# One table for the adds of both mixtures, with a computed wait between neighbours, and one slice per batch in attention

### Which function is being tuned?

```python
def mixture(x):                                  # x: 4096 x 256
    rn = (x - mean) * rsqrt(var + 1e-5) * ln_gamma + ln_beta
    probs = softmax(rn @ gate_w.T)               # 8 experts
    rw, sel = top_k(probs, 2)
    comb = sum(one_hot(sel, 8) * rw[..., None], axis=1)
    h = gelu(einsum('nc,efc->enf', x, w1))       # F = 512
    y = einsum('enf,ecf->enc', h, w2)
    return einsum('enc,ne->nc', y, comb)

x = x + 0.5 * mixture(layernorm(x))
x = x + attention(layernorm(x), Wq, Wk, Wv, Wo)  # 16 heads, d_k 16, d_v 64, causal
x = x + 0.5 * mixture(layernorm(x))
```

### What was edited?

The first mixture gets one table, which starts as the input; the table of zeros, its store, the second load of each batch in attention and the four adds that merged the slices go. With one table, the wait ahead of the add of tile j is read from a row of numbers `landed`. GpSimd lays out, and VectorE corrects, what the neighbour's semaphore must show: the landing of tile j - 1 where j - 1 is an expert's last tile or an unused one, and otherwise 16 less, which is the landing of tile j - 3. From j = 3 on GpSimd loads that number from SBUF into a register for each tile and waits on the register. For j = 1 and 2 it waits for the neighbour as before.

```diff
--- before.py
+++ after.py
@@ -187,6 +187,7 @@
         self.staged = [sb(f"staged{i}", [P, 1024], F32) for i in range(STAGED)]
         self.woff = sb("woff", [P, NS], I32)
         self.ids = sb("ids", [P, NS], I32)
+        self.landed = sb("landed", [P, NS], I32)
         self.expert_of = sb("expert_of", [P, NS, E], F32)
         self.scale = sb("row_scale", [P, NS], F32)
         te = [P, NT, E]
@@ -223,6 +224,7 @@
             self.slot = sb("slot", [P, NT * TOPK], F32)
             self.lane = sb("lane", [P, NT * TOPK], F32)
             self.past = sb("past", [P, NS, E], BF16)
+            self.same = sb("same", [P, NS], F32)
             self.wsel = sb("wsel", [P, NS], F32)
             free = [x[:].rearrange("p a b -> p (a b)").bitcast(F16) for x in self.xf]
             n = HOT_T * TOPK
@@ -283,6 +285,7 @@
         self.hot_used = sem("hot_used")
         self.ids_done = sem("ids_done")
         self.ids_ready = sem("ids_ready")
+        self.landed_counted = sem("landed_counted")
         self.gathered = [sem(f"gathered{i}") for i in range(XG)]
         self.xg_used = sem("xg_used")
         self.xt_hi = sem("xt_hi")
@@ -384,6 +387,8 @@
                 pool.tensor_tensor(w[1][:, cut], m.staged[n % STAGED][:], w[0][:, cut].bitcast(F32), ALU.subtract)\
                     .then_inc(self.lo_done, 1)
 
+        pool.iota(m.landed[:], pattern=[[16, NS // 2], [0, 2]], base=16, channel_multiplier=0)\
+            .then_inc(self.landed_counted, 1)
         done = 0
         for q in range(c.QUARTERS):
             low_parts(range(done, self.EARLY[q]))
@@ -413,8 +418,12 @@
 
             if j == 0:
                 pool.wait_ge(self.sum_started, self.starts)
+            elif len(self.sums) == 1 and j < 3:
+                pool.wait_ge(self.added[1 - j % 2], 16 * ((j - 1) // 2 + 1))
             elif len(self.sums) == 1:
-                pool.wait_ge(self.added[1 - j % 2], 16 * ((j - 1) // 2 + 1))
+                landed = pool.value_load(m.landed[0:1, j - 1:j], min_val=16, max_val=16 * (NS // 2))
+                pool.wait_ge(self.added[1 - j % 2], landed)
+                pool.sem_inc(c.waited, 1)
             elif j > 1:
                 pool.wait_ge(self.added[j % 2], 16 * (j // 2))
             pool.wait_ge(self.y_ready, j + 1)
@@ -538,6 +547,11 @@
         do(dve.tensor_tensor(m.past[:], c.slot_iota[:, 0:NS].unsqueeze(2).to_broadcast(ne),
                              m.endt[:].unsqueeze(1).to_broadcast(ne), ALU.is_ge))
         do(dve.tensor_reduce(m.wsel[:], m.past[:], AX.X, ALU.add))
+        do(dve.scalar_tensor_tensor(out=m.same[:, 0:NS - 1], in0=m.wsel[:, 0:NS - 1], scalar=float(E - 1),
+                                    in1=m.wsel[:, 1:NS], op0=ALU.min, op1=ALU.is_equal))
+        dve.wait_ge(self.landed_counted, 1)
+        do(dve.scalar_tensor_tensor(out=m.landed[:, 0:NS - 1], in0=m.same[:, 0:NS - 1], scalar=-16.0,
+                                    in1=m.landed[:, 0:NS - 1], op0=ALU.mult, op1=ALU.add))
         do(dve.tensor_scalar(m.woff[:], m.wsel[:], float(E - 1), float(WE), ALU.min, ALU.mult))
         do(dve.tensor_scalar(m.wsel[:], m.wsel[:], float(E - 1), float(-E), ALU.min, ALU.add))
         do(dve.tensor_tensor(m.expert_of[:], c.e_iota[:].unsqueeze(1).to_broadcast(ne),
@@ -851,7 +865,6 @@
         self.k = sb("k_rows", [P, SLOTS, T], F32R)
         self.stats = sb("a_stats", [P, TB, 6], F32)
         self.mv = sb("a_mv", [P, 2, TB], F32)
-        self.x_odd = sb("x_odd", [P, TB, C], F32)
         self.var = sb("a_var", [P, TB], F32)
         self.rstd = sb("a_rstd", [P, TB], F32)
         self.xt = parts("xnt", [P, KC, T])
@@ -896,8 +909,6 @@
         self.w_lo = sem("w_lo")
         self.const = sem("const")
         self.x_in = sem("x_in")
-        self.x_odd_in = sem("x_odd_in")
-        self.x_whole = sem("x_whole")
         self.stats_done = sem("stats_done")
         self.mv_done = sem("mv_done")
         self.var_ready = sem("var_ready")
@@ -1031,15 +1042,8 @@
         def walk(b, order):
             for n, (kind, *a) in numbered(order):
                 if kind == "load":
-                    if not isinstance(b, int) or b >= 0:
-                        sp.wait_ge(self.x_in, 16 * (b + 1))
-                        sp.sem_inc(self.c.waited, 1)
-                        sp.wait_ge(self.x_whole, TB * (b + 1))
-                        sp.sem_inc(self.c.waited, 1)
-                    even, odd = [d[bass.ds(TB * P * b + TB * P, TB * P), :].rearrange("(t p) c -> p t c", p=P)
-                                 for d in self.x_d]
-                    sp.dma_start(self.c.x[:, bass.ds(TB * b + TB, TB), :], even).then_inc(self.x_in, 16)
-                    sp.dma_start(m.x_odd[:], odd).then_inc(self.x_odd_in, 16)
+                    rows = self.x_d[0][bass.ds(TB * P * b + TB * P, TB * P), :].rearrange("(t p) c -> p t c", p=P)
+                    sp.dma_start(self.c.x[:, bass.ds(TB * b + TB, TB), :], rows).then_inc(self.x_in, 16)
                 elif kind == "qk":
                     _, w, t = a
                     if w == 0 and t == 0 and (not isinstance(b, int) or b >= 0):
@@ -1128,12 +1132,6 @@
                     self.dve_weights(dve, range(W_CHUNKS))
                 elif kind == "moments":
                     dve.wait_ge(self.x_in, 16 * (b + 2))
-                    dve.wait_ge(self.x_odd_in, 16 * (b + 2))
-                    dve.sem_inc(self.c.waited, 1)
-                    for i in range(TB):
-                        dve.tensor_tensor(row(b, TB + i), row(b, TB + i), m.x_odd[:, i, :], ALU.add)\
-                           .then_inc(self.x_whole, 1)
-                    dve.wait_ge(self.x_whole, TB * (b + 2))
                     dve.sem_inc(self.c.waited, 1)
                     for i in range(TB):
                         dve.bn_stats(m.stats[:, i, :], row(b, TB + i)).then_inc(self.stats_done, 1)
@@ -1330,7 +1328,7 @@
             moe_memory = MoeMemory(nc, scope)
         with ExitStack() as scope:
             attention_memory = AttentionMemory(nc, scope)
-        first = Moe(core, moe_memory, "moe1", [nc.dram_tensor(f"x_after_first{i}", [ROWS, C], F32, kind="Internal") for i in range(2)])
+        first = Moe(core, moe_memory, "moe1", [nc.dram_tensor(f"x_after_first{i}", [ROWS, C], F32, kind="Internal") for i in range(1)])
         attention = Attention(core, attention_memory, first)
         second = Moe(core, moe_memory, "moe2", [out])
         block = ctx.enter_context(nc.Block())
```

### What did one profiled run look like?

One profiled execution on the slowest core, in us unless ns is written; L12 is line 12 of the kernel. 1 busy time (PEld: TensorE's weight loads), 2 busy tenths in 40 slices (PEclk: granted clock), 3 DMA queues, 4 the chain that ended last, 5 costly groups with the idle time before them and its releaser, 6 DMA issues.

```text
span 1634.4 us, 29857 instructions
## 1 busy us (share of the span) xinstructions
PE 1338.2 (82%) x8722; PEld 1084.1 (66%) x8723; DVE 1011.1 (62%) x2597; ACT 729.2 (45%) x1870; POOL 481.9 (29%) x359
## 2 busy tenths in 40 slices
PE   3639999992589889898988989889966369999995
PEld 3628888881367667676666767667645358777775
DVE  7554444443188877777787788777857644444442
ACT  3333333332266555555655556556624243333331
POOL 7516777762000000000000000000008336666664
PEclk9999999996599999999999999999995579999998
DMA  8474444444526125070431607033016524443443
GB/s 282 141 228 66 73 76 73 75 72 106 124 57 144 38 79 103 22 158 0 118 62 56 124 0 163 16 95 60 1 46 195 161 55 66 65 65 65 65 65 46
DMA packets 103713, 143.20 MB, mean 88 GB/s; under 512 B 17520, under 2 KB 69360, under 8 KB 103664
## 3 DMA queue, kind: packets, MB, share of 16 engines
q1 hardware_dynamic: 71408, 87.46, 21.5%
q0 software_dynamic: 27648, 38.36, 14.7%
q10 hardware_dynamic: 4608, 16.78, 3.3%
HBM read 76.62 MB, written 65.94 MB: 87 GB/s over the span
## 4 chain that ended last, share of the span: by engine, by line
PE 64%; DVE 14%; ACT 8%; issue 7%; DMA 5%; POOL 2%; SPq 0%; DVEq 0%; POOLq 0%; ACTq 0%; PEldq 0%
PE psum L73 14%; PE psum L75 11%; PE psum L74 11%; PE psum L1279 7%; PE psum L1267 6%; PE psum L656 4%; ACT p_turned L1093 4%; PE psum L1216 3%; PE psum L583 2%; ACT p_rows L1083 2%; PE psum L650 2%; PE psum L576 2%; DVE negmax L1168 2%; DVE p_rows L1181 1%; DMA out_rows<-y,ids 1%
## 5 line engine op out<-in xcount | busy, mean ns | idle before, releaser
L1083 ACT ACTIVATE p_rows<-psum,negmax 128x512 f32<-128x512 f32 (+3 forms) x512 | 261.6, 537 | 80.2 <-DVE negmax L1168 80.2
L1168 DVE TENSOR_REDUCE negmax<-psum 128x1 f32<-128x512 f32 (+3 forms) x512 | 209.6, 483 | 64.0 <-PE psum L1220 63.5
L680 ACT ACTIVATE h<-psum 128x512 f32<-128x512 f32 x144 | 86.0, 597 | 352.2 <-PE psum L75 352.2
L984 POOL TENSOR_TENSOR a_rstd<-a_var,minus_half 128x4 f32<-128x4 f32 x8 | 8.1, 1012 | 652.8 <-DVE a_var L1145 652.8
L706 DVE TENSOR_TENSOR xt_lo<-psum,xt_hi 128x256 fp32r<-128x256 f32 x144 | 61.2, 425 | 222.2 <-ACT xt_hi L684 222.2
L408 POOL DMA_INDIRECT xg<-moe_xf,ids x144 | 142.0, 986 | 123.6 <-DVE ids L562 67.6
L73 PE MATMUL psum<-w_hi,ht_lo 128*128 x576 | 173.7, 302 | 0.5 <-issue 0.2
L1267 PE MATMUL psum<-ident,p_rows 128*128 128x128 f32 x1280 | 162.6, 275 | 11.0 <-ACT p_rows L1083 7.9
L1181 DVE TENSOR_SCALAR p_rows<-p_rows,factor 128x128 f32<-128x128 f32 (+3 forms) x512 | 163.2, 383 | 4.5
L1267 PEld LDWEIGHTS psum<-ident,p_rows 128*128 128x128 f32 x1280 | 146.7, 142 | 23.2 <-ACT p_rows L1083 11.3
L74 PE MATMUL psum<-w_lo,ht_hi 128*128 x576 | 160.7, 279 | 0.0
(11 more groups left out here) (162 smaller groups left out, 2978.3 us busy)
## 6 DMA issues: line engine op xcount, KB each, us to landing
staged<-in_w ACTq DMA_DIRECT2D x32, 512.0 KB, 3.7
q_rows<-q_rows_d SPq DMA_DIRECT2D x64, 192.0 KB, 8.5
k_rows<-k_rows_d SPq DMA_DIRECT2D x64, 192.0 KB, 9.1
moe_xf<-xf SPq DMA_DIRECT2D x16, 512.0 KB, 4.1
q_rows_d<-xn_or_qk SPq DMA_DIRECT2D x24, 256.0 KB
k_rows_d<-xn_or_qk SPq DMA_DIRECT2D x24, 256.0 KB
x_rows<-in_x SPq DMA_DIRECT2D x4, 1024.0 KB, 14.1
x_after_first<-x_rows SPq DMA_DIRECT2D x4, 1024.0 KB, 8.8
```

What stands on the lines that cost most here:

```text
L1083: last = act.activation(m.rows_of(h)[:, IN_ROWS[i]:IN_ROWS[i] + (i + 1) * P], s[:, AT_QUERY[i]:AT_QUERY[i] + (i + 1) * P], ACT.Exp, bias=m ...
L1168: dve.tensor_reduce(m.negmax[:, i, h % GH:h % GH + 1], s[:, AT_QUERY[i]:AT_QUERY[i] + (i + 1) * P], AX.X, ALU.max, negate=True).then_inc(s ...
```

### What were the times without the change?

| | |
|---|---|
| time, median of 3 | 1644.14 us (1643.49 to 1644.17) |
| profiled execution | 1636.22 us, span 1634.4 us |
| adds of the first mixture, first to last start | 126.2 to 378.2 us |
| start of attention's first load | 392.7 us |
| adds of the second mixture, first to last start | 1337.4 to 1628.3 us |
| busy over the span | PE 1338.2 us (82%), DVE 1011.1 (62%), ACT 729.2 (45%), POOL 481.9 (29%) |
| 180 to 260 us, first mixture | PE busy 79.51 of 80.00 us, POOL 57.12 |
| 560 to 1260 us, mostly attention | PE busy 605.39 of 700.00 us, DVE 536.29 |
| 1330 to 1640 us, second mixture | PE busy 269.66 us, POOL 180.59 |

### What was expected?

It took the second mixture to be bound by adds waiting for the neighbour's landing, the first nearly by TensorE. Terms 36 - 3 + 2 + 9 = 44 us faster, taken as 42: 1602 us, range 1592 to 1634.

### Faster or slower?

The edit saved 2.5% of the run time.

The changed kernel takes 1599.96 us (median of 4, 1598.07 to 1602.52) against 1643.82 us before. The medians differ by 43.9 us. The ratio of the means is 0.9745, 95% interval 0.9712 to 0.9779: faster by 2.5%, about 42 us. The spans of the profiled executions differ by less, 1634.4 - 1600.8 = 33.6 us: that of before, at 1636.22 us, was among the quickest of its kernel, whose other runs took from 1635.66 to 1651.0 us, and that of the change, at 1602.52 us, was the slowest of its four.

A forecast was written before the change was run, and what follows sets the result against it.

The forecast's parts named there:

- the second mixture falls to the first one's pace: Second mixture's adds: without most neighbour waits, from 290.9 to 252.0 us, 39 us gained, less about 3 for tail waits.
- the forecast's 3.55: First mixture before the change: 252.0 us of adds, 3.55 us a tile, the pace the second should reach.
- the register load is hidden: GpSimd's loop in both mixtures: a load of about half a microsecond per tile, mostly running under the gather's 0.99 us.
- The slower outcome named beforehand: Both mixtures: load, register wait and assertion add 0.9 us a tile in series; about 1675 us; slower had chance 0.10.
- the waits at an expert's end cost little: Both mixtures: neighbour waits stay only at an expert's end and in unused tail tiles, about 3 us each.
- the tail: Unused tiles ending each mixture, where neighbour waits stay; second mixture's waits there put at about 3 us.
- attention gains 9 us: Attention: four adds dropped ahead of each batch's moments; 3 us for the first batch, 1 or so for each of seven.
- the zeros ahead of the first mixture cost about 2 us: Ahead of the first mixture: losing the 4 MB of zeros is worth perhaps 2 us.

### Why was the prediction right?

The main cause is the wait for the neighbour's landing in the second mixture. Before, every add of that mixture but the first started only after the add ahead of it had landed, so a tile took as long as an add takes from its start to its landing (3.8 us) and 0.3 us more to the next add: 4.10 us. GpSimd in that mixture, in the trace of before; the gather fits inside the wait:

```profile
1452.12 1.60 POOL L421 DMA_INDIRECT out_rows<-y,ids  x1 [1.24 <-DMA out_rows<-y,ids]
1454.03 0.98 POOL L408 DMA_INDIRECT xg<-moe_xf,ids  x1 [0.30 <-issue]
1456.19 1.59 POOL L421 DMA_INDIRECT out_rows<-y,ids  x1 [1.18 <-DMA out_rows<-y,ids]
```

With the wait kept only where the expert changes and in the unused tiles at the end, a tile takes what TensorE takes, up to the last five. The adds of the second mixture went from 290.9 to 259.1 us in the traces, 31.8 of the span's 33.6 us. With this alone added to the kernel before, it took 1614.64 us against 1644.64; with this alone taken out of the changed kernel, 1632.6 against 1599.96. The forecast of 1602 us, in a range of 1592 to 1634, was met by 1599.96.

**That the second mixture falls to the first one's pace: right.** Up to the 67th add it takes (1573.2 - 1335.6) / 66 = 3.60 us a tile after the change, and (1608.2 - 1337.4) / 66 = 4.10 before. The first mixture took (362.9 - 126.2) / 66 = 3.59 before; the forecast's 3.55 was for the whole of it, with its quicker last adds. TensorE in that stretch of the second mixture, before and after:

```profile
1337.40:1608.20 270.80, 252.66 (x1605) 215.19 (x1604) 118.14 (x333) 91.35 (x201) 170.28 (x132) 1.00 0.40 65
...
1335.60:1573.20 237.60, 235.78 (x1584) 209.72 (x1583) 111.84 (x330) 90.00 (x198) 169.99 (x132) 1.00 0.46 74
```

After the change it is busy 235.78 of 237.60 us at the full granted clock: the mixture is now bound by TensorE.

**That the register load is hidden: right, and it decided the sign.** The slower outcome named beforehand was a load that stood end to end with the gather and the add, in a loop of GpSimd taken as 3.28 us at its tightest (the trace of before also has 3.20). The trace shows that it doesn't stand so. GpSimd's register load and its increment after the wait, with first and last start between 205 and 226 us, and two adds of its timeline:

```profile
L424 POOLq TENSOR_LOAD <-landed x6: 284/288/294, 207.4 to 225.6; - x6
...
L426 POOLq EVENT_SEMAPHORE  x5: 17/17/17, 207.9 to 222.4; - x5
...
207.10 1.59 POOL L430 DMA_INDIRECT x_after_first<-y,ids  x1 [0.37 <-DVE expert_of L716]
210.65 1.59 POOL L430 DMA_INDIRECT x_after_first<-y,ids  x1 [0.67 <-DVE expert_of L716]
```

The number for the add at 210.65 was loaded at 207.4 and its wait was over by 207.9, while GpSimd worked on the add of 207.10. The queue runs ahead of the engine when the wait is already met. Three loads in place of one left the pace where it was: 3.18 us from add to add, and 1603.65 us in all, 3.7 us above the median of the changed kernel with runs that overlap. The Trainium skill, "Advanced Engine Details and Errata", section "Engine Queue Depths", gives GpSimd a queue 8 deep; the trace shows this queue ahead by an add and a gather, and no run here shows its limit. The Trainium skill, "DMA: Bandwidth & Descriptors", section "Latency and other measured facts", puts a floor of about 600 ns under `tensor_load`, without saying from which memory; the trace disagrees for this load from SBUF, with 288 ns, or 0.46 us with its register operations and assertion.

**That the waits at an expert's end cost little: right inside, too small at the tail.** A waited add comes some 4.6 us after its neighbour, 1.0 us more than the mixture's 3.60, and GpSimd makes it up at 3.2 us a tile; TensorE stood idle for 1.8 us in the 66 tiles of the rows above. At the end there is nothing left to hide behind. The last five tiles are unused, and their adds wait each time: from the 67th to the last add the first mixture takes 384.2 - 361.9 = 22.3 us, where it took 378.2 - 362.9 = 15.3 before. In the trace of before two of those adds start 1.89 us apart and so overlap:

```profile
373.01 1.55 POOL L421 DMA_INDIRECT x_after_first<-y,ids  x1 [1.69 <-DVE y L717]
374.90 1.55 POOL L421 DMA_INDIRECT x_after_first<-y,ids  x1 [0.34 <-issue]
```

That is 7 of the 8 us that the first mixture lost; the forecast had 3 for the whole loss. In the second mixture the last five adds were chained before as well, so it lost only 1.3 us there (21.5 against 20.1), but it ended 259.1 - 252.0 = 7.1 us above the first mixture's time before, not 3 above as forecast. The term that was mis-sized is the tail, by some 4 to 5 us in each mixture. Two things were missed: that two tables let the last adds of the first mixture overlap, and that 0.82 us pass from a landing to the next add behind the register wait, rather than the 0.27 of a constant wait. With constant waits in the last five adds the two mixtures took 257.8 and 257.6 us instead of 260.0 and 259.1.

**That attention gains 9 us: near in sum, by other amounts.** Expected were 3 us for the first batch and 1 us or so for each of seven, which adds up to 10 rather than the 9 of the sum. From the last add of the first mixture to the first batch's `a_rstd`, the reciprocal of the standard deviation, it is 405.35 - 384.24 = 21.11 us where it was 404.05 - 378.17 = 25.88: 4.8 us gained. The starts of that instruction for the third to fifth batches, of the changed kernel:

```profile
558.92 1.01 POOL L995 TENSOR_TENSOR a_rstd<-a_var,minus_half 128x4 f32<-128x4 f32 x1 [92.94 <-DVE a_var L1143]
654.60 1.01 POOL L995 TENSOR_TENSOR a_rstd<-a_var,minus_half 128x4 f32<-128x4 f32 x1 [94.67 <-DVE a_var L1143]
750.23 1.01 POOL L995 TENSOR_TENSOR a_rstd<-a_var,minus_half 128x4 f32<-128x4 f32 x1 [94.63 <-DVE a_var L1143]
```

A batch takes 95.7 us; before, the same starts were at 556.42, 653.69 and 750.95, 97.3 apart. The whole 1.6 us of the four adds and the gap behind them was on the path, in six of the seven steps between batches. The seventh, from the second batch to the third, grew by 2.8 us (93.94 against 91.13), with the granted clock of 480 to 500 us at 0.74 where it was 0.91 before. That goes with the clock and not with the code: with the second mixture's waits put back, the same attention code took 90.96 us for this step, at 0.91. Another 3.7 us were lost between the last batch's `a_rstd` and the second mixture's first add, 298.3 us against 294.6, of which 1.7 lie ahead of the second mixture's first load of weights and the rest behind it. It is no fixed price of the change either: with constant waits in the last five adds, and the same code in this stretch, it took 295.2 us. From 160 to 170 us after that `a_rstd` the granted clock was 0.83 in the changed kernel and 1.00 in the other two, which bears on the 1.7; the rest stays open. Of some 14 us gained, about 8 are left in this pair of traces.

**That the zeros ahead of the first mixture cost about 2 us: not contradicted.** The first add came 2.0 us sooner; with the second mixture's waits put back and the rest of the change kept it came 1.1 us sooner, and with constant waits in the last five adds 0.9, so the term is 1 to 2 us.

**That the total came out so close is in part luck.** The errors of the terms don't offset each other. The traces show 4 us less gained in the second mixture than forecast, 5 us more lost in the first and 1 us less gained in attention, all one way: 33.6 us in place of 44. The medians differ by 43.9 us because the traced execution of before was 7.6 us quicker than that kernel's median and that of the change 2.6 us slower than its own. What slows the untraced runs of before is not shown. It fits falls of TensorE's granted clock in attention: the trace of before shows none between its third and its last batch, a batch of the same code in another run, with the clock at 0.50 for part of it, took 101.7 us, and of seven runs of that kernel the two quickest (1635.66 and 1637.52 us) had a mean granted clock of 0.942, the other five (1644.13 to 1651.0) 0.932 to 0.939. Among the runs of the changed kernel time and mean clock show no such order.

### What carries over to other kernels?

Where two stages do the same arithmetic at different paces, the quicker one is the forecast for the slower once the difference between them is removed: 3.59 us a tile in one mixture foretold 3.60 in the other, up to the last five. A wait that is needed only where the data conflict may be computed on the chip and read per step, if the engine's queue can do it while the engine is still working, as here; ask what that queue does meanwhile before adding the instructions to the loop. Price the drain of a pipeline apart from its body: a wait that costs nothing in the body, because something longer runs beside it, costs its full length in the last steps.

### What did the runs show of the hardware that was not expected?

- Where a register wait and an increment stand between a landing and the next add, it starts 0.82 us after the landing; with a constant wait alone it is 0.27 us. Which instruction takes the difference was not separated. When the wait is met in advance it doesn't show: adds come 3.18 us apart.
- 1.36 us of register loads, register operations and assertions per tile in GpSimd's queue left its loop at 3.18 us, with 0.30 us between one indirect DMA and the next, and the kernel at 1603.65 us against 1599.96, with runs that overlap.
- In attention TensorE's granted clock fell at places that differ from trace to trace, from 1.00 to 0.50 (1.2 GHz) in two windows of 4 us and back to 1.00. In three traces a batch with such a dip was 4.3 to 4.4 us longer than those around it: 101.7 us against 97.3, and 99.99 and 100.10 against 95.7. Ahead of the one shown TensorE had been busy 16.15 of 20 us; what brings a dip on was not tested.
